# Keeping the attention result transposed up to the output product

## The diff under test

The result of a step is normalised in the transposed layout.

TensorE's transposes of `ctxT` are gone, in the steps and behind the last one. SyncE's queue stores the four rows of sums to a small DRAM buffer, loads them back as 128 x 16, VectorE inverts them at a later place of the step (group 6), and the queue stores the inverses and loads each of them broadcast over 16 partitions. GpSimd multiplies `ctxT` by that tile and the queue stores the result to a context that now is E x TOK. ScalarE copies the next result to `ctxT` only after that multiplication. The feed-forward block loads the context as transposed halves and hands them to the product with `wo` as they are; its transposes and the copy `cT` are gone.

```diff
@@ attend_block
-CTX_TICK = HG * 2 + 2
+FREE_TICK = HG * 2 + 2
+INVERT_GROUP = 6
-            if HG * g + h == CTX_TICK:
-                order.append(("ctx", 0))
+            if HG * g + h == FREE_TICK:
+                order.append(("free", 0))
-        ctxn = sb("ctxn", [P, QT, HG * D])
-        rden = sb("rden", [P, QT, HG])
+        ctxn = sb("ctxn", [P, QC])
+        den, rden = sb("den_by_query", [P, HG * QC // P]), sb("inverse_by_query", [P, HG * QC // P])
+        inverse = sb("inverse_by_row", [P, QC])
+                def invert_den(it, j):
+                    step = 2 * it + j
+                    sp.wait_ge(ctx_copied, step + 1)
+                    for h in range(HG):
+                        sp.dma_start(scratch["den"][h:h + 1, :], ctxT[32 * h + D:32 * h + D + 1, :]).then_inc(den_stored, 16)
+                    sp.wait_ge(den_stored, HEAD_DMAS * (step + 1))
+                    sp.dma_start(den[:], scratch["den"].rearrange("h (a c) -> (h a) c", a=P // HG)).then_inc(den_loaded, 16)
+                    sp.wait_ge(ctx_rden, step + 1)
+                    sp.dma_start(scratch["inverse"].rearrange("h (a c) -> (h a) c", a=P // HG), rden[:]).then_inc(inverse_stored, 16)
+                    sp.wait_ge(inverse_stored, 16 * (step + 1))
+                    for h in range(HG):
+                        sp.dma_start(inverse[32 * h:32 * h + D, :],
+                                     scratch["inverse"][h, :].partition_broadcast(D)).then_inc(inverse_loaded, 16)
                 def store_ctx(it, j):
                     sp.wait_ge(ctx_norm, 2 * it + j + 1)
-                    sp.dma_start(d.rearrange("b c g p t e -> p (b c g t) e"), ctxn[:]).then_inc(ctx_stored, 16)
+                    for h in range(HG):
+                        sp.dma_start(d[:, :, :, h * D:(h + 1) * D, :].rearrange("b c g e t -> (b c g e) t"),
+                                     ctxn[32 * h:32 * h + D, :]).then_inc(ctx_stored, 16)
                         if not (first and i == 0):
+                            invert_den(*((it, 0) if j else (it - 1, 1)))
                             store_ctx(*((it, 0) if j else (it - 1, 1)))
@@ GpSimd
+                def normalise(step, first):
+                    if not first:
+                        pool.wait_ge(ctx_stored, HEAD_DMAS * step)
+                    pool.wait_ge(inverse_loaded, HEAD_DMAS * step + HEAD_DMAS)
+                    nc.gpsimd.tensor_tensor(ctxn[:], ctxT[:], inverse[:], ALU.mult).then_inc(ctx_norm, 1)
                     for j in range(2):
                         pool.wait_ge(pv, KT * (2 * it + j - 1))
                         copy(it, j)
+                        normalise(2 * it + j - 2, False)
@@ TensorE
-                            if t == CTX_TICK and not first:
-                                n = RING_AT["ctx", 0]
-                                ring_free(n, step, exps, first)
-                                pe.wait_ge(ctx_copied, step)
-                                for c in range(QT):
-                                    mm = nc.tensor.transpose(ring[n % 3][:, c * P:(c + 1) * P],
-                                                             ctxT[:, c * P:(c + 1) * P], keep["ident"][:])
-                                mm.then_inc(ctx_tr, 1)
@@ ScalarE
                 def copy_ctx(step):
                     act.wait_ge(pv, KT * (step + 1))
+                    if not (isinstance(step, int) and step == 0):
+                        act.wait_ge(ctx_norm, step)
                     nc.scalar.copy(ctxT[:], pvbank[:]).then_inc(ctx_copied, 1)
@@ VectorE
-                def norm_ctx(step, first_store):
-                    a = ring[RING_AT["ctx", 0] % 3][:].rearrange("p (t h e) -> p t h e", t=QT, h=HG)
-                    dve.wait_ge(ctx_tr, step + 1)
-                    ...
-                    nc.vector.reciprocal(rden[:], a[:, :, :, D]).then_inc(ctx_rden, 1)
-                    dve.wait_ge(ctx_rden, step + 1)
-                    nc.vector.tensor_tensor(ctxn[:].rearrange("p t (h d) -> p t h d", h=HG), a[:, :, :, 0:D],
-                                            rden[:].unsqueeze(3).to_broadcast([P, QT, HG, D]), ALU.mult).then_inc(ctx_norm, 1)
+                def invert(step):
+                    dve.wait_ge(den_loaded, 16 * step + 16)
+                    nc.vector.reciprocal(rden[:], den[:]).then_inc(ctx_rden, 1)
-                at = EARLY + (CTX_TICK + 1) // 2
+                at = EARLY + PER_GROUP * INVERT_GROUP
@@ ffn_block
-        cx = sb("ctx_in", [P, 4, E])
+        cx = sb("ctx_in", [P, 4, 2, P])
-                    for dst, src in ((cx, scratch["ctx"]), (xn, io["x"])):
-                        sp.dma_start(dst[:, j2, :], src[bass.ds(n * P, P), :]).then_inc(in_loaded[j2], 16)
+                    sp.dma_start(cx[:, j2], cv[:, :, bass.ds(n * P, P)]).then_inc(in_loaded[j2], 16)
+                    sp.dma_start(xn[:, j2, :], io["x"][bass.ds(n * P, P), :]).then_inc(in_loaded[j2], 16)
-                        sp.wait_ge(s["c_tr"], here[0] + 1)
+                        sp.wait_ge(s["wo_mm"], here[0] + 1)
-                    if t := tile(v, j, 2):
-                        ...
-                            mm = nc.tensor.transpose(HB[:, k * P:(k + 1) * P], cx[:, j2, k * P:(k + 1) * P], ident[:])
-                        mm.then_inc(s["c_tr"], 1)
                     if t := tile(v, j, 1):
-                        pe.wait_ge(s["cT_done"], n + 1)
+                        pe.wait_ge(in_loaded[j2], 32 * (v2 + 1))
-                            mm = nc.tensor.matmul(OB[:, 0:E], cT[:, k * P:(k + 1) * P], wo[:, k, :], start=k == 0, stop=k == 1)
+                            mm = nc.tensor.matmul(OB[:, 0:E], cx[:, j2, k, :], wo[:, k, :], start=k == 0, stop=k == 1)
-                        nc.scalar.copy(cT[:], HB[:, 0:2 * P]).then_inc(s["cT_done"], 1)
```

More of the change, by code:

```diff
@@ L402, in attend_block @@
         pv, v_ready, ones_ready = sem("pv_done"), sem("v_ready"), sem("ones_ready")
-        ctx_copied, ctx_tr, ctx_rden = sem("ctx_copied"), sem("ctx_transposed"), sem("ctx_rden")
-        ctx_norm, ctx_stored = sem("ctx_normed"), sem("ctx_stored")
+        ctx_copied, ctx_rden, ctx_norm, ctx_stored = sem("ctx_copied"), sem("ctx_rden"), sem("ctx_normed"), sem("ctx_stored")
+        den_stored, den_loaded = sem("den_stored"), sem("den_loaded")
+        inverse_stored, inverse_loaded = sem("inverse_stored"), sem("inverse_loaded")
+        HEAD_DMAS = 16 * HG
         m_neg, m_hi, m_lo, m_tr = sem("m_neg"), sem("m_hi"), sem("m_lo"), sem("m_transposed")
@@ L493, in store_max @@
                     sp.dma_start(dst.rearrange("r a h t -> r (a h) t"), mrows[:, :]).then_inc(m_rows, 16)
-                cdst = scratch["ctx"].rearrange("(b c t p) (g e) -> b c g p t e", b=B, c=S // QC, p=P, g=NG)
+                cdst = scratch["ctx"].rearrange("(g e) (b c t) -> b c g e t", b=B, c=S // QC, g=NG)
+                def invert_den(it, j):
[11 more added lines that the diff above has]
+                                     scratch["inverse"][h, :].partition_broadcast(D)).then_inc(inverse_loaded, 16)
                 def store_ctx(it, j):
@@ L533, in _ @@
                     four_steps(u, u == 0, u == UNITS - 1)
+                invert_den(LAST, 1)
                 store_ctx(LAST, 1)
-                sp.wait_ge(ctx_stored, 16 * STEPS)
+                sp.wait_ge(ctx_stored, HEAD_DMAS * STEPS)
             @block.gpsimd
@@ L541, in _ @@
                 nc.gpsimd.memset(ones[:], 1.0).then_inc(v_set, 1)
-                pool.wait_ge(v_set, 3)
+                nc.gpsimd.memset(inverse[:], 0.0).then_inc(v_set, 1)
+                pool.wait_ge(v_set, 4)
                 def copy(it, j):
@@ L549, in copy @@
                     nc.gpsimd.tensor_copy(vb[j][:, :, :, 0:D], src.rearrange("p t (h d) -> p t h d", h=HG)).then_inc(v_ready, 1)
+                def normalise(step, first):
[3 more added lines that the diff above has]
+                    nc.gpsimd.tensor_tensor(ctxn[:], ctxT[:], inverse[:], ALU.mult).then_inc(ctx_norm, 1)
                 for j in range(2):
                     copy(0, j)
-                with pool.Fori(1, LAST + 1) as it:
+                for j in range(2):
+                    pool.wait_ge(pv, KT * (1 + j))
+                    copy(1, j)
+                    normalise(j, j == 0)
+                with pool.Fori(2, LAST + 1) as it:
                     for j in range(2):
@@ L556, in _ @@
                         copy(it, j)
+                        normalise(2 * it + j - 2, False)
+                for j in range(2):
+                    normalise(2 * LAST + j, False)
             @block.tensor
@@ L606, in ring_free @@
                         pe.wait_ge(exped, exps + (t + 1))
[L607 to L610, removed]
+                    elif what == "maxt":
                         pe.wait_ge(m_evac, step + 2)
@@ L693, in _ @@
                 pv_group(TICKS * (STEPS - 1), 1, KT - 1)
[L694 to L699, removed]
             @block.scalar
@@ L752, in finish_max @@
```

(44 more changed lines are left out.)

## The computation

```python
def attention(inputs, Wq, bq, Wk, bk, Wv, bv, Wo, bo):      # B, S, E = 4, 2048, 256; H, D = 16, 16
    q, k, v = (split_heads(inputs @ W + b) for W, b in ((Wq, bq), (Wk, bk), (Wv, bv)))
    scores = jnp.einsum('bhqd,bhkd->bhqk', q, k) * scale + bias[None]     # bias: slope of the head times distance
    attn = jax.nn.softmax(scores, axis=-1)
    ctx = jnp.einsum('bhqk,bhkd->bhqd', attn, v)
    return ctx.transpose(0, 2, 1, 3).reshape(B, S, E) @ Wo + bo

x = layernorm(x + attention(x, ...))
h = silu(fp4_linear(x, w_gate)) * fp4_linear(x, w_up)       # fp4_linear: both operands to FP4 in blocks of 16 and back
x = layernorm(x + fp4_linear(h, w_down))                    # 256 -> 704 -> 256
```

## The kernel as it stood

| | |
|---|---|
| time, median of 3 runs | 3660.35 us (3656.96 to 3662.28) |
| profiled execution, its time | 3658.55 us |
| profiled execution, its span | 3656.7 us |
| TensorE busy (share of the span) | 3565.5 us (98%) |
| VectorE busy | 3170.1 us (87%) |
| ScalarE busy | 2654.4 us (73%) |
| GpSimd busy | 576.6 us (16%) |
| mean granted TensorE clock | 0.983 |

### One profiled run, no edit

One profiled execution on the slowest core, in us unless ns is written; L12 is line 12 of the kernel. 1 busy time (PEld: TensorE's weight loads), 2 busy tenths in 40 slices (PEclk: granted clock), 3 DMA queues, 4 the chain that ended last, 5 costly groups with the idle time before them and its releaser, 6 DMA issues. The chain is left out here.

```text
span 3656.7 us, 117388 instructions
## 1 busy us (share of the span) xinstructions
PE 3565.5 (98%) x44716; PEld 1717.0 (47%) x44716; DVE 3170.1 (87%) x3808; ACT 2654.4 (73%) x4945; POOL 576.6 (16%) x843
## 2 busy tenths in 40 slices
PE   9969999999999999999999999999999989999998
PEld 5514444444444444444444444444444436777776
DVE  7869999989998998999899989998999938888887
ACT  5618888878887887888788878887888873334333
POOL 0000000000000000000000000000000006777776
PEclk9959999999999999999999999999999999999999
DMA  7731111010101020101011110101020001111110
GB/s 205 192 57 29 23 22 29 18 32 14 41 5 41 5 41 8 39 14 32 20 26 23 23 29 17 36 11 41 5 41 5 5 24 38 39 42 40 39 43 22
DMA packets 104442, 129.61 MB, mean 35 GB/s; under 512 B 43324, under 2 KB 96212, under 8 KB 100972
## 3 DMA queue, kind: packets, MB, share of 16 engines
q1 hardware_dynamic: 104054, 123.41, 14.4%
HBM read 80.91 MB, written 41.94 MB: 34 GB/s over the span
## 5 line engine op out<-in xcount | busy, mean ns | idle before, releaser
L740 DVE TENSOR_REDUCE slot_max<-max_bank 128x1 f32<-128x1024 f32 x2048 | 2418.9, 1220 | 280.8 <-PE max_bank L563 276.6
L729 ACT ACTIVATE probs<-ring 128x512 f32<-128x512 f32 x4096 | 2237.1, 598 | 442.4 <-PE ring L563 391.1
L563 PE MATMUL ring<-q_stack,k_stack 104*32 104x512 bf16 x16384 | 1439.5, 381 | 25.6 <-issue 19.1
L563 PE MATMUL max_bank<-k_stack,q_stack 102*32 102x512 bf16 x16384 | 1267.1, 384 | 26.4 <-DMA k_stack<-k_parts 21.0
L594 PE MATMUL pv_bank<-probs,v_step 128*32 128x512 f32 x8192 | 1063.0, 593 | 0.2 <-ACT probs L729 0.2
L563 PEld LDWEIGHTS max_bank<-k_stack,q_stack 102*32 102x32 bf16 x16384 | 444.9, 97 | 703.9 <-issue 303.8
L563 PEld LDWEIGHTS ring<-q_stack,k_stack 104*32 104x32 bf16 x16384 | 439.8, 95 | 702.8 <-ACT probs L729 323.0
L546 POOL TENSOR_TENSOR v_step<-ones 128x64 f32<-128x64 f32 x64 | 19.5, 304 | 2651.5 <-PE pv_bank L594 2651.4
L594 PEld LDWEIGHTS pv_bank<-probs,v_step 128*32 128x32 f32 x8192 | 251.2, 110 | 190.3 <-issue 3.3
L961 PE MATMUL gu_bank<-gate_up_T,xqT 128*128 128x352 f32 x1024 | 327.6, 463 | 1.6 <-ACT xqT L1053 1.5
L961 PEld LDWEIGHTS gu_bank<-gate_up_T,xqT 128*128 128x128 f32 x1024 | 185.0, 190 | 97.2 <-ACT xqT L1053 13.0
(11 more groups left out here) (100 smaller groups left out, 2018.6 us busy)
## 6 DMA issues: line engine op xcount, KB each, us to landing
k_stack<-k_parts SPq DMA_DIRECT2D x96, 256.0 KB
q_stack<-q_parts SPq DMA_DIRECT2D x90, 256.0 KB
q_parts<-parts_q SPq DMA_DIRECT2D x64, 192.0 KB, 2.9
k_parts<-parts_k SPq DMA_DIRECT2D x64, 192.0 KB, 3.1
xT<-in_xT SPq DMA_DIRECT2D x16, 512.0 KB, 3.8
context<-ctxn SPq DMA_DIRECT2D x64, 128.0 KB, 2.0
ctx_in<-context SPq DMA_DIRECT2D x64, 128.0 KB, 2.1
x_in<-in_x SPq DMA_DIRECT2D x64, 128.0 KB, 2.1
```

The costliest lines, as they stand in the source:

```text
L563: mm = nc.tensor.matmul(out[32 * s:32 * s + 32, cols:cols + QC], lhs[0:rows, at + 32 * s:at + 32 * s + 32], rhs[0:rows, rhs_at:rhs_at + QC ...
L729: nc.scalar.activation(probs[:, t % (2 * HG), :], ring[RING_AT["score", t] % 3][:], ACT.Exp).then_inc(exped, 1)
L740: nc.vector.tensor_reduce(smax[:, n:n + 1], mbank[n % 2][:], axis=AX.X, op=ALU.max).then_inc(mslot, 1)
```

## A guess before measuring

The prediction took TensorE to set the pace in attention and, without a gap, in the feed-forward stage. Terms of -44 (attention transposes), -14 (feed-forward) and +13 us (border) gave -45 us: 3615 us expected, between 3595 and 3640.

## On the chip

Change in run time: +0.55%.

The changed kernel takes 3681.23 us (median of 11 runs, 3667.49 to 3684.66), the kernel before 3658.05 us (11 runs, 3655.41 to 3662.28): the ratio is 1.0055, 95% interval 1.0044 to 1.0066. It is slower by 0.55%, and its runs spread two and a half times as wide.

A forecast was written before the change was run, and what follows sets the result against it.

The forecast's parts named there:

- the new DMAs of the inner steps: Attention steps: no term in the sum; a cost only if slow legs made VectorE wait for the sums at group 6.
- The transposes in attention: Attention: removing the four transposes of the result from 63 steps saves 0.71 us each, 44 us.
- The feed-forward block was forecast to win 14 us: Feed-forward stage: dropping the context's transpose saves 0.22 us on each of 64 tiles, 14 us.
- TensorE is without a gap: Feed-forward stage: TensorE runs again without a gap, so the 0.22 us per tile counts as gain.
- the output product would still cover ScalarE's copy of xqT: Feed-forward tiles: with the context's transpose gone, the output product still hides ScalarE's copy of xqT; no size given.
- The border: From the last step's copy of ctxT to the next stage's first load: 17 us instead of 3.9, a 13 us loss.
- the legs: Border: five DMA legs in sequence, about 2.4 us each plus 0.4 us per further issue, 15.6 us.
- The 1.5 us for the inverse and GpSimd: Border: the inverse and GpSimd's work add 1.5 us to the DMA legs.
- The way in which it was to turn slower: Attention: doubled leg times stop VectorE, and TensorE, 1 us or more per step, giving about 3690 us; slower had chance 0.07.

## Afterwards

### Why the forecast of a gain was wrong

The kernel was forecast to go from 3660 to 3615 us and went from 3658 to 3681.

**The main cause, which the forecast did not have: stops of TensorE for want of instructions, 41 us in the profiled execution.** In the run with the feed-forward transposes put back, whose attention is the same, they cost 32 us. The step that failed is that the new DMAs of the inner steps were put at nothing, unless VectorE had to wait for them. SyncE's queue works in order. The change put two waits for other engines (VectorE's inverse, GpSimd's product) and two round trips through DRAM ahead of the late 256 KB pieces of the next unit's keys and queries. Three or four of these are then due at once and leave together, behind a store of 128 KB. Instruction packets of 16 KB come about every 7.7 us. Behind such a bunch the packet came 10.1 to 12.6 us after the one before, and TensorE stopped in the middle of a run of matmuls: 20 stops of 1.0 to 3.2 us from one start to the next make 33 of the 41 us, and each ended 3.0 to 3.7 us after the start of such a late packet. After three of them the granted clock fell as well; these steps lost 4.3 to 4.8 us where two others with a stop of about the same length lost 2.9, so by an estimate from these steps 5 of the 41 us are the clock's.

That the bunches make the stops was shown from both sides. With the same work and the pieces spread over the step, the loss fell from 41 to 1 us and the kernel took 3645.3 us, 12.6 us less than the kernel before: so much of the forecast gain is there. With nothing of the change but a wait that bunches the pieces, the kernel before went from 3657.9 to 3678.7 us with 17 us of such losses. That it is the instruction packet for which TensorE waits is read from the times of the packets; no run changed them alone. Why the changed kernel lost more than these 17 us stays open: it has the store ahead of the pieces, and in half of the steps concerned it sends four at once, not three. With the store moved behind the pieces it took 3656.0 us and lost 12.1 us in such steps, but that also spread the four pieces from 1.4 us over 2.5 to 3.1, so the two are not told apart.

**The transposes in attention were mis-sized: 44 us were forecast, 22 came.** A group is four score tiles and their value product. The forecast took the whole excess of the group with the transposes, 3.30 less 2.59 us, as theirs. The group fell to 2.83 us. In it ScalarE also copies the finished bank, 0.59 us, and its exponentials then run without a pause (rows of one group of the changed kernel: start us, us, engine, line, operation, idle time before it):

```profile
1335.68 4.54 ACT L753 ACTIVATE probs<-ring 128x512 f32<-128x512 f32 x8
...
1338.52 0.10 PEld L602 LDWEIGHTS ring<-q_stack,k_stack 104*32 104x32 bf16 x4 [0.55 <-ACT probs L753]
```

Eight exponentials take 4.54 us back to back, and a score tile's weight load waits 0.55 us for them, where such a wait in the groups around it is 0.31 to 0.33 us. While TensorE transposed, ScalarE caught up, so part of the transposes had been free. This is read from the trace and was not tested by a run of its own. With 0.04 us more in the group in which TensorE transposes the row maxima and 0.03 in the last, a step without stops fell from 42.49 to 42.13 us.

**The feed-forward block was forecast to win 14 us and won 0.5.** The step that failed is "TensorE is without a gap", taken to mean that it sets the pace. A tile took 9.72 us before and after, and still 9.72 with the two transposes put back into the changed kernel. The forecast said that the output product would still cover ScalarE's copy of xqT, for which the gate product waits. In the kernel before it just did: from the last matmul of the output product to the first of the gate product pass 0.24 us on the mean of 41 tiles, where the product's own matmuls follow one another after 0.216. In the changed kernel 0.42 us pass there, and the gate product starts 0.05 us after the copy in every tile looked at. So of the 0.22 us that TensorE was given back, 0.17 became a wait for that copy. In the changed kernel the copy waits behind the output activation, and that one behind GpSimd's bias; that this chain sets the pace is read from the trace and was not tested. The row of the copy in the kernel before, 3307.80 to 3308.15 with the gate product at 3308.21, showed that there was next to no time to win.

**The border was forecast to lose 13 us and lost 9.4.** The mechanism was right: nothing covers the last step, and five DMA legs follow one another. The term that was too large is the legs: the forecast took 2.4 us for each, from a row that had the border's barrier in it, and 15.6 us for the five with their further issues; they took 11.7. The 1.5 us for the inverse and GpSimd, for which the forecast named no row, came to 0.25 and 1.26.

**The way in which it was to turn slower did not happen.** It was to be VectorE waiting for the sums. VectorE waited for them in the last two of the 64 steps alone; in one of the others the sums landed at 1342.87 and the inverse began at 1348.6. It was SyncE's queue that waited for VectorE, and the cost came through what stood behind it.

The terms as measured in the two profiled executions: -22 from the transposes, +41 from the stops, -5 at the six ends of TensorE's loop (26.6 for 31.3 us), +9.4 at the border, -0.5 in the feed-forward block, together +23 us, the 22.6 us between the two spans. The -5 is not the change's doing: in the run with the feed-forward transposes put back, the same attention, the loop ends took 31.0 us.

### What to carry to other kernels

Where one queue issues both small dependent DMAs and large loads that are due at set times, a wait put ahead of the loads bunches them; read the issue times of the large loads on the queue's own timeline, not only whether they land in time. An idle time for which the profile names no releaser ("issue") in the middle of a run of matmuls is to be held against the DMA traffic just ahead of it and the times of the instruction packets. And before an engine is said to set the pace, look for an instruction of it that starts a few hundredths of a microsecond after another engine's result.

### What the hardware showed that was not expected

TensorE's supply of instructions is not apart from the data's traffic. With three or four pieces of 256 KB queued at once, the 16 KB instruction packet started about 5 us late in the worst steps of the changed kernel (1365.00, due near 1360), as the last packets of the pieces ended, and TensorE went on 3.2 us after the packet's start (1368.21). A long distance between packets is not enough by itself: two packets that came 12.2 and 12.3 us behind the one before cost under 0.2 us.

The end of TensorE's loop, where it goes back to the loop's start, costs too, in every kernel here: 31.3 us at six loop ends of the kernel before, 5.2 us each. At one of them the last matmul starts at 1454.41, an instruction packet at 1454.57, and TensorE resumes at 1458.17, 3.60 us after that packet's start; at the six it is 3.3 to 3.9 us. The granted clock is at its lower level for 3.4 us behind five of them and for 6.8 behind one, which is part of the 5.2. The Trainium skill, page "Runtime: NRT & Kernel Launch", section "Instruction fetch mechanics", says that a taken branch to code outside the blocks at hand has to fetch them before it goes on. The trace agrees: the packet starts only when the stop has begun, and TensorE goes on behind it.

After three of the five longest stops of the changed kernel the granted clock fell as well (one of them; the columns of the windows: stretch, length, busy time and count of PE, PEld, DVE, ACT, POOL, granted clock, DMA share, GB/s):

```profile
1362.00:1368.00 6.00, 3.37 (x55) 1.65 (x48) 3.52 (x3) 3.37 (x7) 0.00 (x0) 1.00 0.40 46
1368.00:1374.00 6.00, 5.79 (x64) 4.03 (x67) 4.21 (x6) 3.34 (x6) 0.00 (x0) 0.72 0.01 3
```

TensorE is busy for 3.37 of 6 us in the stretch of the stop, and in the next one the mean granted clock is 0.72, as 3.4 us of it are at the lower level (1.2 GHz of 2.4); eight matmuls that took 0.64 us took 1.26 (at 1369.65).
